# Five small reorderings in a Strassen-tiled gated feed-forward kernel: bisection, base-weight order, first tiles, first down loads, last stores

### What does this kernel compute?

```python
xn = layernorm(x)                                  # x: 8192 x 4096
s  = silu(xn @ w_gate.T)                           # 8192 x 11008
s  = s with the smallest half of |s| in each row set to 0   # top_k(-|s|, 5504)
attn = (s * (xn @ w_up.T)) @ w_down.T
base = xn @ W.T + b                                # the base weight, 4096 x 4096
lora = sum_e softmax(xn @ Wr.T)_e * 2 * (xn @ A_e.T) @ Bm_e.T   # 4 experts, rank 8
out  = x + attn + base + lora
```

### What was edited?

- The 8 bisection rounds were in gaps 21 to 28 without a break; they go to gaps 21, 23, 24, 26, 27, 29, 30 and 32, that is two to a unit, over four units. Of the 8 counts of a round VectorE does three and ScalarE five, before four and four. Counting starts at gap 34 instead of 30, with the last items four gaps apart, from group 8 on. The second item's load goes one unit later.
- In the base weight's units VectorE forms S3 after the add into EW and not first.
- For the first four row tiles ScalarE normalizes the third and the fourth quarter before it evicts the first and second transposes; a dummy Ln runs ahead.
- At the start of down the quadrant B01 is loaded ahead of A1, A7 and A6, and A1 after all stores of the intermediates. In the first down unit VectorE forms S3 after the subtraction into D1.
- The last output piece is stored in four parts by SyncE, each as soon as it is done, and not in two by GpSimd.

```diff
-GAP_BIS = 21
-GAP_COUNT = 30
+GAPS_BIS = (21, 23, 24, 26, 27, 29, 30, 32)
+GAP_COUNT = 34
+NBD = 3
...
-        out.append(max(ready, out[-1] + (5 if g < 9 else 4)) if out else GAP_COUNT)
+        out.append(max(ready, out[-1] + (5 if g < 8 else 4)) if out else GAP_COUNT)
...
     if k < 2:
-        return GROUPS[g][1]
+        return GROUPS[g][1] + k
...
             load_a(0, 2)
             load_a(0, 3)
-            e.wait_ge(s_pr, 7 * (NU - 1) + D_FREE[1])
-            load_a(0, 1)
             e.wait_ge(s_pr, 7 * (NU - 1) + 7)
             e.wait_ge(s_sb, 2 * NU)
             load_ob(0, B01)
+            for i in range(2):
+                e.wait_ge(s_pst[i], 16 * ((NCP + 1 - i) // 2))
+            load_a(0, 1)
+            e.wait_ge(s_yl[1], 32)
             load_a(0, 7)
             load_a(0, 6)
-            for i in range(2):
-                e.wait_ge(s_pst[i], 16 * ((NCP + 1 - i) // 2))
...
+            s = 4 * NV - 1
+            for j in range(NJ):
+                r, c = 512 * (j // 2) + 256 + 128 * (j % 2), 1024 * (NOP - 1) + 512
+                e.wait_ge(s_do11, 4 * (NV - 1) + j + 1)
+                e.dma_start(out=yd[r:r + 128, c:c + 512], in_=YR[s % 3][:, j, :]).then_inc(s_yt, 16)
...
-            for s in range(4 * NV):
+            for s in range(4 * NV - 1):
                 y_store(s)
...
                 e.wait_ge(s_bm, it + 1)
-                for j in range(4, 8):
+                for j in range(NBD, 8):
                     e.drain()
-                    mm = e.activation(out=JNKA, in_=CB[1][:, j - 4, :], func=AF.Sign, bias=NTM[:, j:j + 1],
+                    mm = e.activation(out=JNKA, in_=CB[j // 4][:, j % 4, :], func=AF.Sign, bias=NTM[:, j:j + 1],
...
+            e.wait_ge(s_eps, 1)
+            e.activation(out=JNK4[:, 0:1], in_=EPS, func=AF.Ln)
             for t in range(4):
                 rstd(t)
                 normalize(t, 0)
                 normalize(t, 1)
+                normalize(t, 2)
                 x_out(t, 0)
-                normalize(t, 2)
+                normalize(t, 3)
                 x_out(t, 1)
-                normalize(t, 3)
-            e.wait_ge(s_eps, 1)
...
             def bisect_counts():
-                for j in range(4):
+                for j in range(NBD):
...
                 e.wait_ge(s_wl[b][slot[B11]], n[B11])
-                e.wait_ge(s_wl[b][slot[B01]], n[B01])
-                e.tensor_tensor(out=wslot(w, "S3"), in0=wslot(w, B01), in1=wslot(w, B11), op=ALU.subtract
-                                ).then_inc(s_ws3, 1)
...
                 else:
                     e.wait_ge(s_wa4, 2 * pair + 2)
+                e.wait_ge(s_wl[b][slot[B01]], n[B01])
+                e.tensor_tensor(out=wslot(w, "S3"), in0=wslot(w, B01), in1=wslot(w, B11), op=ALU.subtract
+                                ).then_inc(s_ws3, 1)
...
-                e.tensor_tensor(out=oslot(v, "S3"), in0=oslot(v, B01), in1=oslot(v, B11), op=ALU.subtract
-                                ).then_inc(s_s3, 1)
+                if v:
+                    e.tensor_tensor(out=oslot(v, "S3"), in0=oslot(v, B01), in1=oslot(v, B11), op=ALU.subtract
+                                    ).then_inc(s_s3, 1)
                 e.tensor_tensor(out=oslot(v, B10), in0=oslot(v, B10), in1=oslot(v, B11), op=ALU.add).then_inc(s_s7, 1)
                 for j in range(NJ):
                     e.wait_ge(s_dp, 28 * v + 4 + j + 1)
                     e.wait_ge(s_dy1, 4 * v + j + 1)
                     e.tensor_tensor(out=D1[j], in0=D1[j], in1=obank(v, 1, j), op=ALU.subtract).then_inc(s_dq, 1)
+                if v == 0:
+                    e.wait_ge(s_ol[slot[B01]], n[B01])
+                    e.tensor_tensor(out=oslot(v, "S3"), in0=oslot(v, B01), in1=oslot(v, B11), op=ALU.subtract
+                                    ).then_inc(s_s3, 1)
```

More of the change, by code:

```diff
@@ L60 @@
 NG = len(GROUPS)
-NBIS = 8
 NSAMP = 1024
@@ L275, in build_nc @@
         s_yl = [ctx.enter_context(nc.semaphore(f"s_yl{i}")) for i in range(3)]
+        s_yt = ctx.enter_context(nc.semaphore("s_yt"))
         s_ys = [ctx.enter_context(nc.semaphore(f"s_ys{i}")) for i in range(3)]
@@ L498, in _ @@
                     load_a(kb + 1, 6)
+            s = 4 * NV - 1
[3 more added lines that the diff above has]
+                e.dma_start(out=yd[r:r + 128, c:c + 512], in_=YR[s % 3][:, j, :]).then_inc(s_yt, 16)
             for i in range(3):
-                e.wait_ge(s_ys[i], 32 * ((4 * NV + 2 - i) // 3))
+                e.wait_ge(s_ys[i], 32 * ((4 * NV + 1 - i) // 3))
+            e.wait_ge(s_yt, 16 * NJ)
         @blk.gpsimd
@@ L899, in gap @@
             def gap(n):
-                if GAP_BIS <= n < GAP_BIS + NBIS:
-                    bisect(n - GAP_BIS)
+                if n in GAPS_BIS:
+                    bisect(GAPS_BIS.index(n))
                 for k in range(len(ITEMS)):
@@ L1111, in bisect_turn @@
                 e.drain()
-                e.tensor_scalar(out=IND[:, 0:4], in0=C8[:, 0:4], scalar1=NSAMP / 2.0, scalar2=0.5, op0=ALU.is_gt,
+                e.tensor_scalar(out=IND[:, 0:NBD], in0=C8[:, 0:NBD], scalar1=NSAMP / 2.0, scalar2=0.5, op0=ALU.is_gt,
                                 op1=ALU.subtract)
-                e.tensor_scalar(out=IND[:, 4:8], in0=C8[:, 4:8], scalar1=0.0, scalar2=0.5, op0=ALU.is_gt,
+                e.tensor_scalar(out=IND[:, NBD:8], in0=C8[:, NBD:8], scalar1=0.0, scalar2=0.5, op0=ALU.is_gt,
                                 op1=ALU.subtract)
@@ L1140, in sample_gap @@
                     e.tensor_scalar(out=NTM, in0=MEAN, scalar1=-1.0, scalar2=None, op0=ALU.mult).then_inc(s_bm, 1)
-                elif GAP_BIS <= n < GAP_BIS + NBIS:
-                    if n > GAP_BIS:
-                        bisect_turn(n - GAP_BIS - 1)
+                elif n in GAPS_BIS:
+                    it = GAPS_BIS.index(n)
+                    if it:
+                        bisect_turn(it - 1)
                     bisect_counts()
-                elif n == GAP_BIS + NBIS:
-                    bisect_turn(NBIS - 1)
+                elif n == GAPS_BIS[-1] + 1:
+                    bisect_turn(len(GAPS_BIS) - 1)
                     e.drain()
@@ L1447, in out_unit @@
                 e.wait_ge(s_ol[slot[B11]], n[B11])
-                e.wait_ge(s_ol[slot[B01]], n[B01])
+                if v:
+                    e.wait_ge(s_ol[slot[B01]], n[B01])
                 if v // NOP == LAST:
```

### What did one profiled run look like?

One profiled execution on the slowest core, in us unless ns is written; L12 is line 12 of the kernel. 1 busy time (PEld: TensorE's weight loads), 2 busy tenths in 40 slices (PEclk: granted clock), 3 DMA queues, 4 the chain that ended last, 5 costly groups with the idle time before them and its releaser, 6 DMA issues.

```text
span 3638.1 us, 47122 instructions; the slowest of 8 cores (3623.3 to 3638.1 us)
## 1 busy us (share of the span) xinstructions
PE 3562.2 (98%) x16832; PEld 1622.8 (45%) x16832; DVE 2491.9 (68%) x3077; ACT 894.4 (25%) x1483; POOL 310.8 (9%) x439
## 2 busy tenths in 40 slices
PE   5999999999999999999999999999999999999999
PEld 3444434444444444444444444444444444444444
DVE  6784587667666679876777667766566666656665
ACT  5441156656655553200000000000000000000000
POOL 0000000000000000000100000000121111111111
PEclk8999999999999999999999999999999999999999
DMA  6763858555645457648964444444977867867864
GB/s 223 239 216 118 162 120 165 139 134 128 142 136 127 127 161 229 197 148 176 187 172 148 143 151 145 151 141 133 314 244 240 287 209 251 284 212 266 274 217 145
DMA packets 235556, 673.20 MB, mean 185 GB/s; under 512 B 108880, under 2 KB 108880, under 8 KB 211520
## 3 DMA queue, kind: packets, MB, share of 16 engines
q1 hardware_dynamic: 168736, 417.52, 39.0%
q0 software_dynamic: 66592, 252.67, 23.5%
HBM read 501.68 MB, written 162.66 MB: 183 GB/s over the span
## 4 chain that ended last, share of the span: by engine, by line
PE 92%; DMA 2%; DVE 1%; DVEq 1%; ACT 1%; issue 1%; SPq 1%; ACTq 0%; POOLq 0%; POOL 0%
PE PSA L628 54%; PE PSA L767 28%; PE PSA L713 9%; DMA BIG<-wo 2%; DVEq L1364 1%; SPq L375 1%; DMA BIG<-wgu 1%; PE PSA L595 0%; ACT OB L878 0%; PE PSA L771 0%; DVE OB L1105 0%; DMA BIG<-x 0%; PE PSA L607 0%; ACT OB L894 0%; ACT BIG L833 0%
## 5 line engine op out<-in xcount | busy, mean ns | idle before, releaser
L628 PE MATMUL PSA<-BIG 128*128 128x512 bf16 x9632 | 2083.0, 379 | 9.2 <-ACT OB L913 6.7
L628 PEld LDWEIGHTS PSA<-BIG 128*128 128x128 bf16 x9632 | 942.6, 98 | 1148.6 <-issue 15.5
L767 PE MATMUL PSA<-BIG 128*128 128x512 bf16 x4816 | 1051.7, 379 | 5.0 <-DVE OB L1462 5.0
L767 PEld LDWEIGHTS PSA<-BIG 128*128 128x128 bf16 x4816 | 471.5, 98 | 574.7 <-issue 7.6
L894 ACT ACTIVATE OB<-OB,SC 128x1024 bf16<-128x1024 bf16 (+1 forms) x352 | 397.4, 1129 | 167.0 <-DVE OB L1093 141.3
L713 PE MATMUL PSA<-BIG 128*128 128x512 bf16 x1792 | 397.7, 382 | 19.3 <-DVE OB L1363 13.7
L713 PEld LDWEIGHTS PSA<-BIG 128*128 128x128 bf16 x1792 | 174.2, 98 | 233.3 <-issue 33.6
L1316 DVE TENSOR_TENSOR OB<-PSA,OB 128x512 f32<-128x512 f32 x86 | 59.4, 691 | 256.8 <-PE PSA L628 219.0
L1171 DVE TENSOR_SCALAR_CACHE_REDUCE OB<-OB,SC 128x1024 bf16<-128x1024 bf16 (+1 forms) x176 | 220.9, 1255 | 20.4 <-issue 4.9
L952 ACT ACTIVATE OB<-PSA 128x512 f32<-128x512 f32 x64 | 38.1, 597 | 691.0 <-PE PSA L767 679.5
L921 ACT ACTIVATE OB<-PSA 128x512 f32<-128x512 f32 x86 | 50.6, 588 | 572.5 <-PE PSA L628 572.5
(11 more groups left out here) (156 smaller groups left out, 2405.0 us busy)
## 6 DMA issues: line engine op xcount, KB each, us to landing
BIG<-wgu SPq DMA_DIRECT2D x344, 512.0 KB, 4.0
BIG<-wo SPq DMA_DIRECT2D x48, 1408.0 KB, 8.4
BIG<-wo SPq DMA_DIRECT2D x64, 1024.0 KB, 6.6
yp<-OB POOLq DMA_DIRECT2D x128, 512.0 KB, 7.8
OB<-yp POOLq DMA_DIRECT2D x128, 512.0 KB, 6.6
pd<-OB POOLq DMA_DIRECT2D x43, 896.0 KB, 6.2
BIG<-pd SPq DMA_DIRECT2D x21, 1408.0 KB, 14.8
st<-OB POOLq DMA_DIRECT2D x43, 512.0 KB, 4.0
```

What stands on the lines that cost most here:

```text
L628: mm = e.matmul(gbank(i, k), src[:, 128 * kk:128 * kk + 128], XA[:, APOS[m], kk, :], start=(start and kk == 0), stop=(kk == 15), skip_grou ...
L767: mm = e.matmul(obank(v, grp, j), a[:, k, 128 * j:128 * j + 128], b[:, 512 * k:512 * k + 512], start=(start and k == 0), stop=(k == n - 1 ...
```

### How long did it take before?

| | |
|---|---|
| time, median of 3 | 3642.57 us (3640.9 to 3666.57) |
| the profiled execution | 3640.05 us, its slowest core's span 3638.1 us |
| spans of the cores | 3623.3 to 3638.1 us |
| granted TensorE clock, mean of the core | 0.994 |
| TensorE busy (matmul) | 3562.2 us, 98% |
| VectorE busy | 2491.9 us, 68% |
| ScalarE busy | 894.4 us, 25% |
| GpSimd busy | 310.8 us, 9% |
| DMA | 673.20 MB, mean 185 GB/s |

### What did the forecast say?

TensorE was taken to bound the kernel, with only its 76 us of standing still to gain; the five terms summed to 30 to 34 us, taken as 31, giving 3611 us, range 3603 to 3622.

### Did it help?

The kernel now needs 1.0% less time.

The change makes the kernel faster by about 1%: 3607.4, 3609.7 and 3612.3 us in three executions, against 3640.9 to 3666.6 in seven before; the ratio is 0.9899, its 95% interval 0.9873 to 0.9926. (In five of the eight executions of the changed kernel, and in some of other kernels, one die ran at a lowered TensorE clock, which makes the median over all eight 4012.77 us; such executions are left out of every time and ratio here.) The measured times lie close to the forecast of 3611 us and inside its range. The slowest core's span fell from 3638.1 to 3605.8 us, by 32.3 us.

A forecast was written before the change was run, and what follows sets the result against it.

The forecast's parts named there:

- the four terms that gained: Base weight minus 12 to 13 us, bisection 7 to 8, start 4 to 5, last store about 3.
- down's start: First down unit: D1 subtraction first, B01's load not behind A1's, A1 still in time; minus 4 to 5 us.
- VectorE's order in the base weight's units: Every second half-unit: S3 behind the EW add brings it over 2 us earlier; minus 12 to 13 us.
- the start: First tiles: early Ln hides 1.3 us, order saves part of a microsecond per tile, S3 2.2 us; minus 4 to 5.
- The bisection: Gate stage: two rounds per unit instead of three, and three counts, give VectorE room; minus 7 to 8 us.
- the 76 us in which TensorE stands still: Whole kernel: TensorE is busy 3562.2 of 3638.1 us, so only its 76 us of standing still can be gained.
- The end: Last store: a quarter of it, issued by SyncE, saves about 3 us.
- The way to the other side: Late loads collide at down's start, 15 us; later counts crowd gate units, half a microsecond in some 40; about 3647 us.

### Why was the prediction right, and where it was not?

The time was right: 3611 us was forecast, and the changed kernel took 3607.4, 3609.7 and 3612.3 us, a ratio of 0.9899 (0.9873 to 0.9926), which sits on the mark of 1% that I had given a chance of one in four to be passed. In a later batch the change took the kernel from 3635.6 to 3603.5 us. But that the sum, 30 to 34 us, came so close to the 31.7 us by which the stages shrank was partly luck: the four terms that gained were forecast some 7 us too small together, and the fifth, down's start, some 7 us too good. Each by itself:

**The main cause of the gain: VectorE's order in the base weight's units.** The step said that S3, formed ahead of the EW addition, held TensorE's third product, and that moving it would take 12 to 13 us away. With S3 put first again, and nothing else touched, the kernel took 3618.5 us instead of 3603.5, the two base stages 213.1 and 204.2 us instead of 207.2 and 197.4, together 12.7 us, and TensorE stood 13.2 us in 8 waits for that addition again, which the changed kernel does not show at all. It worked because S3 is wanted one product later than the addition and a product takes 3.5 us, while S3 takes 2.29. An addition further on in the same units now holds TensorE for 3.7 us in 3 waits, so the next limit is near. The extra 2.2 us that I booked under the start for S3 in the very first unit are within these 12.7: I counted them apart, so the place of S3 was forecast some 2 us too high in all.

**The bisection: right, and too small.** The step said that three rounds to a unit overfill VectorE and that spreading them gives 7 to 8 us. With the old spread, shares and count gaps back, the gate stage took 1051.6 us instead of 1041.6, 10.0 us, and the kernel 11.9 us more; TensorE's waits for evictions, 6.8 us, and for quadrant sums came back. The waits were sized rightly: TensorE's waits in the gate stage were 9.1 us before the change and 1.4 after, on the mean of the cores. The missing term is the granted clock. Around the end of the longest of these waits, 5.85 us, TensorE's clock stood at 0.50, 1.2 instead of 2.4 GHz, for 6.8 us on six cores and 3.4 on two, before the change and again with the old bisection; in 6.8 us 14 matmuls were done where the changed kernel does 32. Half of the time worked at half clock, 1.9 us on the mean, is an estimate of what that cost, and the changed kernel has no such stretch there; 0.6 us of the 10.2 stay open. The window that I showed for the step, 395 to 512 us, ended just after this stretch began, at 510.4. So the premise that only the 76 us in which TensorE stands still can be gained was wrong too: some of its busy time was slow. The term to use was the whole stage against its like: the up stage has the same products without a bisection and took 1039.5 us, the gate stage 1051.8, so at most 12.3 us were to be had and 10.2 came.

**The start: right in kind, and too small.** The step said 4 to 5 us, of which 2.2 were for S3 and do not belong here; the first base product began 5.5 us earlier (54.7 to 49.2 us). The order of ScalarE, for which I gave part of a microsecond per tile, carries it, at over 1 us per tile: with the order alone put back that product began at 53.2 us, 4.7 later than in the changed kernel beside it, and the kernel took 3609.4 us instead of 3603.5. In the old order ScalarE idled 1.05 us in a tile before its first eviction, from the second tile on, and the third normalization now fills that. The early Ln moves one table load of 1.28 us off the path; in the changed trace the load starts at 3.84 us, while x is still being loaded. From the end of VectorE's last instruction on the first tile's statistics to the first transpose it took 3.67 us before and 2.39 after (core 5), 1.28 less. The Trainium skill's page "ScalarE: Activation LUTs", in "What ACT_TABLE_LOAD costs", gives about 1283 ns for one load, and the trace agrees with 1.28 us.

**The end: right, and too small.** I gave 3 us to storing the last piece in quarters by SyncE. From the last product to the end of the span it took 8.7 us before and 3.4 after, a gain of 5.3 us, and every run with the new stores had means of 3.2 to 3.4; no run put the old stores back. In the changed kernel the output's pieces of 512 KB through GpSimd took a median of 7.4 us from issue to landing, the quarters of 256 KB through SyncE 2.3 us. Whether the size, the queue or the quiet at the kernel's end makes this difference was not tried apart.

**Down's start: the step that failed.** I wrote that the D1 subtraction would go first, that B01's load would no longer queue behind A1's, and that A1, issued late, would still land in time, for a gain of 4 to 5 us. All three came true and the gain did not: down took 1060.7 and, in a second sample, 1059.0 us where it had taken 1057.8, and with loads and S3 put back as before it took 1058.0 us and the kernel 3602.3 instead of 3603.5 us. TensorE's wait of up to 5.0 us for the subtraction turned into one of up to 8.0 us for the D1 addition; on the mean of the cores all its waits at down's start grew by 2.1 us, from 3.3 to 5.3, and its work at half clock there cost 0.9 us more by the same estimate, together about the 2.9 us by which down grew. What I had overlooked is that SyncE issues in order: the new wait for a partial sum, meant for A7 and A6, also holds the next unit's quadrants, issued 37.5 us into down instead of 23.2, and VectorE forms the next unit's S4 from them ahead of that addition. But to take that wait away did not give the time back: without it the quadrants went out 21 us into down, the D1 addition was in time, and TensorE stood up to 10.3 us for a partial sum instead; the kernel took 3606.7 us. What the three orders have in common is the amount of data: A1 to A7, the quadrants of two units, three partial sums and the last stores of the intermediates. In the changed kernel the DMA engines were busy 100% of the time at 334 GB/s between 2580 and 2600 us, and 98% at 322 GB/s in down's first 40 us before the change (core 5). Each of these orders put a wait of a few microseconds at another product, which fits a limit by the DMA but does not prove one: a fourth order, or loads that start earlier, were not tried, and the DMA share was only 32% between 2530 and 2550 us on core 5 before the change, ahead of down. The sign of what is left, 0 to 3 us to the worse, is not settled: the whole kernel's times with either order differ by 1.2 us, less than they scatter.

**The way to the other side** that I named, late A1, A7 and A6 in collision with the partial sums' loads and 15 us of new waits, is near to what came, at some 3 us; the counts that begin four gaps later cost nothing that the gate stage shows, 1041.6 us against 1039.5 of the up stage.

### What carries over to other kernels?

When an engine forms several operands in one unit, sort them by the time at which TensorE wants each, not by the time at which its inputs are there; one instruction of 2.3 us in the wrong place was worth 12.7 us here over eight units. To price such a wait for a whole stage, take the stage against one with the same products and without the work in question, rather than a window of it, and read the granted clock just behind the longest wait: here it added some 2 us to 7.7 us of waits. And before reordering loads, read the DMA share of the stretch: at 98 to 100% the three orders tried here only chose which product waits, and a wait put into the one program that issues all loads holds every load behind it.

### What did the runs show of the hardware that was not expected?

Down's length goes with the neighbour. In the eight traces there are 32 pairs of neighbouring cores (0 and 1, 2 and 3, 4 and 5, 6 and 7), and in 31 of them the core that began down later, counted from its own first instruction, took longer for it, in the changed kernel 1064.1 against 1058.4 us, 1063.2 against 1056.9, 1063.8 against 1057.4 and 1063.1 against 1058.4. In the exception the two began 0.5 us apart. The up stage, whose loads are light (157 GB/s between 1514 and 2560 us on core 5 before the change), took 1039.4 to 1039.5 us on every core of every trace. So it looks as if the two cores of a pair share what down's first loads need, and the later one finds it taken; that was read from the traces and no run tested it. The Trainium skill's page "HBM Reference", in "Specifications (TRN2)", says that the two cores of a domain share its bandwidth, about 358 GB/s each; the 322 and 334 GB/s of the crowded windows above lie somewhat below that, and the trace agrees in that much.
